# All steps of two pipelined attentions written out, with another order of work at the seam between steps

## The diff under test

All steps are Python-unrolled; there is no hardware loop in either attention. On DVE, the masked key copies move to earlier places: in layer 0 from (9,2), (9,3) to (9,0), (9,1), in layer 1 from (7,3), (8,1), (8,3), (9,0) to (7,1), (7,3), (9,0), (9,1). `place_rows` moves from (9,1) to place (1,0) of the next step. The statistics of the second norm move from (0,3) and (1,2) to ahead of the first maximum and to (0,0). Layer 1's `combine` is spread from slot 2 over (2,2), (3,0), (4,0), with the first norm's statistics behind it. On POOL, `tokens_out(.., 0)` moves from the head of the step to behind the products that make `AO`, and `rows_out` from the head to behind the square `SQ`; both stand ahead of the two operations that finish `H2`.

```diff
--- before.py
+++ after.py
@@ -319,17 +319,11 @@
         SV_SILU, SV_LAM, SV_MOD = 6, 8, 24
 
         block = ctx.enter_context(nc.Block())
-        loop_first, loop_steps = 6, (NB - 9) // 3 * 3
         attn_w = ["Wq", "Wk", "Wv", "Wo"]
 
         def steps(eng, step):
 
-            for i in range(-2, loop_first):
-                step(i, i % 3)
-            with eng.Fori(loop_first, loop_first + loop_steps - 2, 3) as i:
-                for r in range(3):
-                    step(i + r, (loop_first + r) % 3)
-            for i in range(loop_first + loop_steps, NB + 3):
+            for i in range(-2, NB + 3):
                 step(i, i % 3)
 
         def stages(i):
@@ -1241,6 +1235,8 @@
                         dve.wait_ge(s_x, 16 * (NB // 4 - 1))
                     for s in range(SLOTS):
                         units = list(chunk(L, s)) if s2 else []
+                        if s5 and s == 0:
+                            stats(i - 2, 1, e_x1, e_st2, e_ag2, e_h2, 0)
                         for k in range(4):
                             for u in units[k:k + 1]:
                                 maxima(i + 1, u)
@@ -1263,12 +1259,14 @@
 
                     s1, s2, s3, s4, s5, s6 = stages(i)
                     if not isinstance(i, int) or i + 3 < NB:
-                        if L and s == 2:
-                            combine(i + 3, k)
-                        if (s, k) in ((4, 0), (4, 2)) if L else (s, k) in ((2, 2), (3, 2)):
-                            stats(i + 3, 0, e_x2 if L else None, e_stats, e_aggr, e_xn, int((s, k) in ((4, 2), (3, 2))))
-                    if s5 and (s, k) in ((0, 3), (1, 2)):
-                        stats(i - 2, 1, e_x1, e_st2, e_ag2, e_h2, s)
+                        if L and (s, k) in ((2, 2), (3, 0), (4, 0)):
+                            combine(i + 3, s - 1)
+                        if (s, k) in ((4, 2), (5, 1)) if L else (s, k) in ((2, 2), (3, 2)):
+                            stats(i + 3, 0, e_x2 if L else None, e_stats, e_aggr, e_xn, int((s, k) in ((5, 1), (3, 2))))
+                    if s5 and (s, k) == (0, 0):
+                        stats(i - 2, 1, e_x1, e_st2, e_ag2, e_h2, 1)
+                    if s6 and (s, k) == (1, 0):
+                        place_rows(i - 3, bass.ds((i - 3) * QB, QB))
                     if s4 and (s, k) == (1, 3):
                         wait(dve, e_tok, L, i - 1)
                         wait(dve, e_rsl if L else e_ao, L, i - 2)
@@ -1311,7 +1309,7 @@
                     if s5 and (5, 2) <= (s, k) <= (8, 0):
                         route(i - 2, s, k)
                     if s5 and (s, k) == (8, 0):
-                        place(i - 2, 0)
+                        place(i - 2)
                     if s4 and (s, k) == (8, 2):
                         b = i - 1
                         wait(dve, e_y, L, b)
@@ -1320,12 +1318,11 @@
                         v.tensor_tensor(YG[:, :, :], MI[:, 0:T].rearrange("p (q d) -> p q d", q=QB),
                                         MB[:, 0, :].unsqueeze(1).to_broadcast([P, QB, D]), ALU.mult
                                         ).then_inc(e_yg.sem, 1)
-                    if s5 and (s, k) == (9, 1):
-                        place(i - 2, 1)
-                    if s1 and (s, k) in (((9, 2), (9, 3)) if L == 0 else ((7, 3), (8, 1), (8, 3), (9, 0))):
+                    masked = [(7, 1), (7, 3), (9, 0), (9, 1)] if L else [(9, 0), (9, 1)]
+                    if s1 and (s, k) in masked:
 
                         b, o = i + 2, (ph + 2) % 3
-                        j = [(7, 3), (8, 1), (8, 3), (9, 0)].index((s, k)) if L else k - 2
+                        j = masked.index((s, k))
                         if j == 0:
                             wait(dve, e_ku, L, b)
                             wait(dve, e_cmm, L, b - 3)
@@ -1412,12 +1409,8 @@
                         wait(dve, e_wt, L, b, 3)
                         v.tensor_tensor(L2[:, :], L2[:, :], M1[:, :], ALU.subtract).then_inc(e_wt.sem, 1)
 
-                def place(b, part):
-
-                    tiles = bass.ds(b * QB, QB)
-                    if part:
-                        place_rows(b, tiles)
-                        return
+                def place(b):
+
                     wait(dve, e_posps, L, b)
                     wait(dve, e_pos, L, b - 1)
                     v.tensor_tensor(POS[:, :, :], MI[:, 0:QB * NEXP].rearrange("p (q e) -> p q e", q=QB),
@@ -1583,10 +1576,6 @@
 
                 def step(i, ph):
                     s1, s2, s3, s4, s5, s6 = stages(i)
-                    if s6 and L:
-                        rows_out(i - 3, ph)
-                    if s6 and L == 0:
-                        tokens_out(i - 3, ph, 0)
                     if s5:
 
                         b = i - 2
@@ -1602,6 +1591,8 @@
                                             RS[:, 0:32].rearrange("p (a q g) -> p a q g", a=NG, q=QB)[
                                                 :, :, q, :].unsqueeze(3).to_broadcast([P, NG, 4, 8]),
                                             ALU.mult).then_inc(e_ao.sem, 1)
+                    if s6 and L == 0:
+                        tokens_out(i - 3, ph, 0)
                     if s4 and L == 1:
 
                         b = i - 1
@@ -1623,6 +1614,8 @@
                         wait(pool, e_aou, L, b, own=w_pool)
                         wait(pool, e_ss, L, b - 1, own=w_pool)
                         g.tensor_tensor(SQ[:, :, :], AOU[:, :, :], AOU[:, :, :], ALU.mult).then_inc(e_sq.sem, 1)
+                    if s6 and L:
+                        rows_out(i - 3, ph)
                     if s5:
 
                         b = i - 2
```

## The computation

```python
for L in (0, 1):
    h = layernorm(x) * (1 + ca) + sa
    # L = 0: 16 heads of 8, rotary embedding, causal softmax, biases
    # L = 1: 32 heads of 4 in pairs, softmax(2g) - lam * softmax(2g+1), RMS norm of each pair, times subln_w
    x = x + ga * attention(h)
    h = layernorm(x) * (1 + cb) + sb
    # L = 0: top 2 of 8 experts, gelu, hidden 512;  L = 1: top 1 of 8, capacity tokens/8, relu, hidden 128
    x = x + gb * experts(h)
```

## Baseline

| | |
|---|---|
| profiled execution | 2564.21 us, span 2562.4 us, 60447 instructions |
| busy | PE 77%, VectorE (DVE) 67%, ScalarE (ACT) 53%, GpSimd (POOL) 51% |
| granted TensorE clock, mean | 0.899 |
| instruction DMA | 1.79 MB and 1.34 MB |
| layer 0, `KM` in the chain of waits | starts 571.17, 596.23, 649.64, 674.70 us |
| layer 0, `place_rows` on DVE at one seam | 513.82 to 516.11 us, then `KM` from 516.25 |
| layer 1, `place_rows` on DVE at one seam | 1767.03 to 1768.67 us, next maxima from 1769.04 |
| layer 1, `rows_out` on POOL in that step | 1769.17 to 1774.28 us |

### Profiler output for the unedited kernel

The page is one execution under the profiler, slowest core; times in us unless marked ns, Lnnn a source line. Parts: engine busy times, 40 slices in busy tenths (PEclk is TensorE's granted clock), DMA queues, the critical chain, the costliest instruction groups (busy, mean ns, idle before and its releaser), DMA issues.

```text
span 2562.4 us, 60447 instructions
## 1 busy us (share of the span) xinstructions
PE 1972.9 (77%) x16313; PEld 1273.8 (50%) x16391; DVE 1711.6 (67%) x4514; ACT 1358.8 (53%) x2969; POOL 1316.8 (51%) x1808
## 2 busy tenths in 40 slices
PE   2677777777777749998498888888888888888454
PEld 1455555545455539998144444444444444444232
DVE  3577676666777532221589988889889898998222
ACT  1354444444444524443177766677667776777411
POOL 1145454545545431111337766766667666765645
PEclk7899898888889869999599999999999999999766
DMA  6122222222222123343222222222122222221143
GB/s 187 49 70 84 61 81 59 70 72 62 80 62 81 46 72 124 121 126 92 55 56 72 77 65 66 76 75 73 56 81 72 64 73 69 70 67 44 51 139 114
DMA packets 172289, 199.50 MB, mean 78 GB/s; under 512 B 32158, under 2 KB 135918, under 8 KB 172016
## 3 DMA queue, kind: packets, MB, share of 16 engines
q1 hardware_dynamic: 157680, 165.87, 23.1%
q0 software_dynamic: 14336, 30.50, 3.9%
HBM read 120.11 MB, written 79.27 MB: 78 GB/s over the span
## 4 chain that ended last, share of the span: by engine, by line
PE 37%; DVE 17%; issue 15%; DMA 12%; POOL 8%; SPq 5%; ACT 5%; DVEq 1%; POOLq 0%; ACTq 0%
PE OB L861 6%; DVE MX L1351 6%; PE AB L822 5%; PE CS L844 5%; PE CS L1033 5%; PE AB L1021 4%; DMA max_dram<-MTS 3%; DMA parts_dram<-PARTS 3%; DMA QS<-max_dram 2%; SPq L486 2%; PE MI L885 2%; PE AB L826 2%; DVE KM L1333 2%; POOL QK L1644 2%; SPq L481 1%
## 5 line engine op out<-in xcount | busy, mean ns | idle before, releaser
L1351 DVE TENSOR_REDUCE MX<-AB 128x2 f32<-128x512 f32 (+1 forms) x1408 | 925.1, 681 | 242.6 <-PE AB L822 119.5
L708 ACT ACTIVATE PT<-CS 128x512 f32<-128x512 f32 x1408 | 759.8, 602 | 184.9 <-PE CS L844 149.1
L844 PE MATMUL CS<-QS,KM 128*128 128x256 bf16 (+1 forms) x3072 | 538.5, 270 | 8.9 <-issue 3.7
L822 PE MATMUL AB<-KM,QS 96*128 96x512 bf16 x1024 | 397.5, 404 | 54.4 <-DVE MX L1351 24.6
L861 PE MATMUL OB<-PT,VB 128*32 128x256 f32 (+1 forms) x6144 | 385.8, 369 | 6.6 <-ACT PT L708 0.4
L844 PEld LDWEIGHTS CS<-QS,KM 128*128 128x128 bf16 x3072 | 282.1, 102 | 172.9 <-ACT PT L708 33.8
L861 PEld LDWEIGHTS OB<-PT,VB 128*32 128x32 f32 x6144 | 162.6, 109 | 150.9 <-issue 76.7
L822 PEld LDWEIGHTS AB<-KM,QS 96*128 96x128 bf16 x1024 | 102.0, 100 | 192.0 <-DVE MX L1351 120.2
L1654 POOL TENSOR_TENSOR RMS<-RMS,NHALF 128x32 f32<-128x32 f32 x32 | 174.4, 5450 | 4.8 <-POOL RMS L1652 3.9
L1709 POOL DMA_INDIRECT xs<-H,SIDX x128 | 135.4, 1058 | 75.4 <-issue 38.2
L1722 POOL DMA_INDIRECT GY<-ys,GIS x128 | 140.3, 1096 | 59.0 <-issue 30.0
(11 more groups left out here) (265 smaller groups left out, 3679.4 us busy)
## 6 DMA issues: line engine op xcount, KB each, us to landing
parts_dram<-PARTS SPq DMA_DIRECT2D x192, 128.0 KB
QS<-parts_dram SPq DMA_DIRECT2D x384, 64.0 KB
MB<-mod_dram SPq DMA_DIRECT2D x64, 320.0 KB, 3.4
xs<-KM SPq DMA_DIRECT2D x32, 385.0 KB, 3.2
KU<-parts_dram SPq DMA_DIRECT2D x64, 192.0 KB
KM<-xs SPq DMA_DIRECT2D x71, 128.0 KB, 2.1
ys<-OT SPq DMA_DIRECT2D x71, 128.0 KB, 1.7
KU<-parts_dram SPq DMA_DIRECT2D x64, 128.0 KB
```

The lines of the kernel that those rows point to most:

```text
L708: nc.scalar.activation(PT[:, (2 * G + kb) % 4, g0 * w:g1 * w], CS[n % 3][:, :], ACT.Exp).then_inc(e_exp.sem, 1)
L822: mm(bank[:, :].rearrange("p (j t) -> p j t", j=2), QS[0:ROWS, o, c, q * P:q * P + P], KM[0:ROWS, o, j:j + 2, c, :], start=True, stop=True ...
L844: x = mm(CS[n % 3][:, g * w:g * w + w], KM[:, o, j, c, kb * P:kb * P + P], QS[:, o, c, T - w:T], start=(g == 0), stop=bool(L), skip_group_ ...
L1351: v.tensor_reduce(dst, src, AX.X, ALU.max).then_inc(e_amax.sem, 1)
```

## Timing with the edit

The kernel now needs 2.7% more time.

The changed kernel takes 2630.6 us, the median of 4 runs (2626.14 to 2638.42), against 2562.03 us for the kernel before: a ratio of 1.0267 (95% interval 1.0235 to 1.0298), slower.

What follows compares the result with a forecast made beforehand. Both attentions were taken to run at the pace of a chain through VectorE, GpSimd, the key and query parts' DMA and TensorE; 46 + 22 - 52 = +16 us gave about 2575 us, range 2500 to 2630 us.

Steps and rivals of the forecast that it cites:

- the likeliest case, slower: Whole kernel: slower than before, chance 0.47, against 0.43 for faster and 0.10 for the same.
- +46 for layer 0: Layer 0 attention: middle value of 28 to 64 us lost over 28 steps to GpSimd's new order.
- +22 for layer 1: Layer 1 attention: middle value of a net loss of 0 to 1.5 us a step, up to 43 us.
- -52 for the loop: Both attentions: removing seven loop turns in each layer gains about 52 us, called nearly sure.
- The loop's turn: Both attention loops: a turn costs about 3.3 us in layer 0, 4.2 us in layer 1.
- Layer 1's wait for H2: Layer 1, TensorE: may wait 2 to 3 us because 5.1 us of row scatter precede modulated H2.
- the netting: Layer 1: H2 wait of 2 to 3 us against a 1.5 us shorter seam, net 0 to 1.5 us.
- the shorter seam: Layer 1, where TensorE transposes the row maxima once a step: the seam gets about 1.5 us shorter.
- Layer 0, forecast +28 to +64 us: Layer 0, GpSimd: two scatters ahead of QK and placement ahead of the reciprocal cost 1 to 2.3 us a step.
- Key copies in layer 0: Layer 0: copies 2.3 us earlier bring little, since the first maxima also wait for the query parts.

## Looking back

### Why the prediction was wrong, point by point

**The measured outcome and its cause.** The change made the kernel 2.67% slower, 2562.03 to 2630.6 us, because GpSimd's row scatter of layer 1 (`rows_out`: four operations that fill the rows, and two indirect scatters) was put between the reciprocal of the softmax sums (`RS`, made by VectorE) and the residual of the query and key parts (`RES`). In that stretch GpSimd also finishes `H2`, the modulated second norm, which TensorE waits for; ScalarE waits for `RES`. The row scatter takes 5.17 us there in the step shown by the trace. With nothing else altered than the two indirect scatters moved out of that stretch, the kernel took 2506.19 us, and layer 1 shrank from 1180.5 to 1061.6 us between its first and last step.

| kernel | us | layer 0 | layer 1 |
|---|---|---|---|
| before | 2562.03 to 2570.38 in three comparisons | 795.5 | 1096.3 |
| before, only written out | 2490.72 | 755.3 | 1062.7 |
| written out, VectorE's new order only | 2630.69 | 816.1 | 1132.5 |
| written out, GpSimd's new order only | 2669.91 | 800.9 | 1191.9 |
| the change (both) | 2630.6 | 777.0 | 1180.5 |
| the change, row scatter right behind H2 | 2677.25 | 777.8 | 1223.5 |
| the change, two scatters behind AO | 2506.19 | 776.2 | 1061.6 |
| the change, rows ahead of RS, scatters at the end | 2492.4 | 770.6 | 1046.0 |

The layer columns are from one profile each: first to last transpose of the row maxima (`NM`), 31 steps a layer.

A step of layer 1 is a circle, and the traces give the mean length of its parts (start to start, 22 to 27 steps between 1380 and 2280 us). `RSL` is GpSimd's first operation on `RS`; the parts are rounded:

| kernel | `NM` to `RS` | `RS` to `RSL` | `RSL` to `RES` | `RES` to next `NM` | step, us |
|---|---|---|---|---|---|
| before, only written out | 7.9 | 1.3 | 6.0 | 19.4 | 34.5 |
| the change (both) | 8.9 | 0.6 | 9.8 | 19.5 | 38.7 |
| the change, row scatter right behind H2 | 8.7 | 0.6 | 11.1 | 19.9 | 40.4 |
| the change, two scatters behind AO | 9.8 | 0.6 | 6.4 | 17.7 | 34.6 |
| the change, rows ahead of RS, scatters at the end | 9.1 | 0.6 | 5.9 | 18.3 | 33.9 |

Of the 4.2 us by which a step became longer, 3.8 us lie between `RSL` and `RES`, where the row scatter was put.

**The size: forecast 2575 us with 2500 to 2630, measured 2630.6.** The direction of the likeliest case, slower, came true, though at a chance of only 0.47; the time lies just outside the range. The sum was +46 for layer 0, +22 for layer 1 and -52 for the loop; its +16 us gives 2578 us, which was rounded to 2575. Measured, against the kernel that is only written out: +21.7 and +117.8, and for the loop -76.6. All three terms were mis-sized, and layer 1's decided it.

**The loop's turn, forecast 52 us, measured 76.6 us (2567.3 to 2490.72).** The mechanism was right: writing out 21 of 37 steps of each layer removes the time in which nothing is issued at a turn. I priced a turn by the difference between looped steps with and without one, 3.3 and 4.2 us. By layers the gain is 40.2 and 33.6 us, so 5.7 and 4.8 us for each of the seven turns. That is more than the price by neighbouring steps, because the steps between turns also became a little shorter: in layer 0 a looped step without a turn took 25.06 us, a written-out one 24.4 us on average (755.3 / 31). TensorE's granted clock between 1350 and 2250 us went from 0.97 to 1.00 with the loop gone. Part of a turn's price is the clock behind it: in one step behind a turn, four transposes took 1.11 us, after 2.73 us without issue and at a granted clock of 0.50, where they took 0.66 us elsewhere. The Trainium skill, "Advanced Engine Details and Errata", section Control Flow Timing, gives about 51 ns for a branch and 108 ns for compare-and-branch; a turn here costs some 50 times the latter. The branch alone is timed by no run, and none tells whether the rest is loading of instructions, register work, or engines that meet again after it.

**Layer 1's wait for H2, forecast 2 to 3 us a step with a net of at most 1.5, measured 3.36 us and a net of 3.8.** The mechanism, TensorE waiting for `H2` behind the row scatter, was right, and the profile before held it: `H2` was ready 0.7 us before TensorE wanted it, and 5.1 us were put ahead of it. The step that failed is the netting: the prediction took off 1.5 us for the shorter seam, and counted nothing for what comes behind the wait.

- The wait: TensorE waited 94.3 us in 28 steps for `H2` between 1350 and 2450 us, 3.4 us each.
- The seam's gain did not shorten the step. TensorE's wait for `NM` did fall, from 44.2 us in 28 steps to 7.5 us in 26. But even with the two scatters out of the way a step took 34.6 us against 34.5 us without VectorE's new order: the stretch up to `NM` was 1.7 us shorter and `RS` came 1.9 us later behind it. Part of that is the placement, 1.4 us on VectorE in the step looked at, which now stands ahead of `RS`. With GpSimd's new order in both kernels, VectorE's order was worth 11.4 us in layer 1, 0.4 us a step.
- What comes behind the wait: TensorE came back at a lower clock, 0.61 from 1802.7 to 1806.5 us after 1.00 before the wait. Chain of waits of the changed kernel, the sixteen values matmuls right behind that wait and the next sixteen of that chain:

```profile
1802.67 0.41 PE MI L929 x2
...
1804.22 1.87 PE OB L855 x16
...
1810.01 1.00 PE OB L855 x16
```

- `RES`, behind `H2` in the same queue, was 3.8 us later behind `RSL` as well. With the two scatters out of the stretch, the part from `RES` to the next `NM` fell too, from 19.5 to 17.7 us. How this divides between the wait for `H2`, the clock and the late `RES` was not separated.

**Where the prediction looked in the queue.** It checked `H2` against its user and not `RES`, which stands behind it. The run with the row scatter moved to right behind `H2` shows that `RES` is just as tight: TensorE's wait for `H2` went, ScalarE waited 98.1 us in 24 steps for `RES` instead, TensorE 91.5 us for ScalarE's exponentials, and layer 1 grew by another 43 us. My own first theory, that only `H2` mattered, fell with it.

**Layer 0, forecast +28 to +64 us, measured +21.7 us.** The forecast was that two token scatters ahead of GpSimd's sum `QK`, and the placement ahead of `RS`, delay `QK`, and that VectorE's earlier key copies bring little. With GpSimd's new order alone the loss was 45.6 us (800.9 against 755.3 us), as forecast: from `RS` to `QK` took 6.7 us on average instead of 5.2 us (steps between 200 and 800 us). VectorE's new order took 23.9 us of that back, which the sum did not have. With both, `RS` to `QK` took 5.3 us, so the scatters' delay was nearly gone, and `RS` came 0.6 us later behind `NM`. In one step of the changed kernel `H2` ended at 573.29 us, VectorE's rotary products, which `QK` also needs, at 573.3 us, and `QK` started at 573.46 us. Which part of VectorE's order brought the gain was not separated.

**Key copies in layer 0, forecast "little": right for the copies.** With the copies late, in the kernel that is only written out, TensorE's first maxima waited 47.0 us for the query parts (26 steps, 200 to 900 us) and never for the copies; with the copies early it was 43.5 us, again never for the copies.

**The two halves do not add.** VectorE's new order costs 140 us alone, GpSimd's alone 179 us, both together 140 us. With placement behind the seam, a scatter at the head of GpSimd's step waits 7.43 us for its rows and holds up the norm; with the scatter moved alone, it lies on the chain. On top of GpSimd's new order VectorE's brings 39 us (2669.91 to 2630.6 us), most of it in layer 0. In layer 1 it brings little once the scatters are out of the way: with only the two scatters moved, layer 1 took 1061.6 us, as with the old order (1062.7 us). With the rows ahead of `RS` and the scatters at the end of the step it took 1046.0 us, 16.7 us less, but that is GpSimd's new place for them as well, and this place was not tried with VectorE's old order. Layer 0 keeps 15 us of loss, and the total of 2492.4 us is that of the merely written-out kernel, 2490.72 us, within the runs' spread.

### What to carry to other kernels

When an operation moves within an in-order queue, list everything behind it that another engine waits for, with the slack of each from the trace, and count the full length of what is put ahead of the tightest; time won elsewhere in the step is not to be subtracted unless it is shown to shorten the step: here a seam that was shorter by 1.7 us was followed by a reciprocal that came 1.9 us later. Put work that nobody waits for into an idle gap of the queue, here 4.41 us before `RS` and 3.56 us before the norm. Where a change has two parts, time the sure one alone: the loop's 76.6 us were hidden under the rest.

### What the runs showed of the hardware that was not expected

- A turn of a hardware loop of three long steps on five engines costs 3.3 to 4.2 us by neighbouring steps and 4.8 to 5.7 us by what writing it out gained. In layer 1, TensorE shows 18.0 us without issue at six turns, 2.7 to 3.3 us each.
- Behind the wait of 3.36 us for `H2`, TensorE's granted clock was 0.61 (1802.7 to 1806.5 us) where it had been 1.00 before the wait: the sixteen values matmuls took 1.87 us instead of 1.00 us. The kernel's granted clock between 1350 and 2250 us was 1.00 only written out, 0.94 with the change, 0.90 with the scatter right behind `H2`, 0.99 with the scatters behind AO. These are the two levels 1.2 and 2.4 GHz mixed. The Trainium skill, "TensorE: Matmul & The Clock Gate", section What's actually happening, says that the clock has two levels and falls when the engine is idle; the trace agrees.
- The power with exponent -0.5 on GpSimd takes 0.72 us for 128x2 and 5.45 us for 128x32 elements, and the latter is the largest single item behind `RES`.
